# Two mixture-of-experts stages: dispatch by slot tables, and bodies of three and of two blocks

### What is the reference?

```python
# stage 2: 8 experts, hidden 512, each node goes to its best two, summed unweighted
_, idx = top_k(x @ Wg + bg, 2)
mask = one_hot(idx, 8).sum(axis=-2)
h = gelu(einsum('td,edh->teh', xf, W1) + b1)
y = einsum('teh,ehd->ted', h, W2) + b2
out = einsum('ted,te->td', y, mask)
# stage 6: 16 experts, hidden 512, best two, weighted by a softmax of the two scores
topk_vals, topk_idx = top_k(x @ gate_w + gate_b, 2)
w = softmax(topk_vals)
h = relu(einsum('bsh,ehf->bsef', x, w1) + b1)
moe = sum(w[..., None] * take((einsum('bsef,efh->bseh', h, w2) + b2), topk_idx), axis=2)
y = layernorm(x + moe) * gamma + beta
```

### Which lines change?

Normalised rows are stored to DRAM in node order as they are made. VectorE builds, with ten one-hot products on TensorE, two tables of 128 rows by one column a block: which node each slot holds, and to which row its output goes. Before each block VectorE copies one column of either table to a fixed place (`staged`); GpSimd gathers the block's tokens with one indirect DMA and scatters its outputs with another, straight to rows ordered by node. The collection is plain DMAs from two queues. An expert may own no block. The loop runs bodies of three and then one to three bodies of two, so that their sum is the number of blocks. The expert biases' product goes behind the loop, the transposed counts of the edge matrices behind the first mixture's routing, and zeroing the slots is gone.

```diff
     v, pe, act, pool, sp = nc.vector, nc.tensor, nc.scalar, nc.gpsimd, nc.sync
     tables = [nc.dram_tensor(f"relation_table{layer}", (R * N, D), F32).ap() for layer in range(2)]
 
-    slots = {tag: nc.dram_tensor(tag + "slots", (MAXB * BS, D), F32).ap() for tag in ("moe0_", "moe2_")}
-
+    token_rows = {tag: nc.dram_tensor(tag + "token_rows", (N, D), F32).ap() for tag in ("moe0_", "moe2_")}
+    expert_rows = {tag: nc.dram_tensor(tag + "expert_rows", (2 * N + TABLE * BS, D), F32).ap() for tag in ("moe0_", "moe2_")}
 
     rows_by_leaf = nc.dram_tensor("rows_by_leaf", (N, D + 1), F32).ap()
...
                         n = layer * CH + c
                         sp.wait_ge(sem(f"gathered{n % LANES}"), 16 * (n // LANES + 1))
                         sp.sem_inc(sem("msg_landed"), 1)
-                        if c % 2 == 0 and c // 2 < MAXB:
-                            zero_block(("moe0_", "moe2_")[layer], c // 2)
...
-            def experts(tag, second, w1, w2, b2):
+            def experts(tag, second, fi, w1, w2, b2):
...
+                rows = token_rows[tag].rearrange("(t p) d -> p t d", p=P)
+
+                for t in range(NT):
+                    sp.wait_ge(sem("xn_ready"), NT * fi + t + 1)
+                    for p0, p1 in ((0, SPLIT), (SPLIT, P)):
+                        sp.dma_start(rows[p0:p1, t], XN[p0:p1, t, :]).then_inc(sem("rows_stored"), 16)
+                sp.dma_start(B2[0:(E2 if second else E0), :], a[b2]).then_inc(sem("b2_in"), 16)
                 sp.wait_ge(sem("routed"), second + 1)
-                sp.dma_start(B2[0:(E2 if second else E0), :], a[b2]).then_inc(sem("b2_in"), 16)
-                n, before = mixture_bodies(sp, second)
...
-                    load_w1(0)
-                    load_w1(1)
-                    load_tokens(0)
-                    load_tokens(1)
-                    load_w2(0)
-                    load_tokens(2)
-                    load_w1(2)
-                    load_w2(1)
-                    load_w2(2)
...
+                with sp.Fori(0, triples) as i:
+                    expert = [block_expert(sp, i * UB + b, second) for b in range(UB)]
+                    load_w1(i, 0, expert[0])
+                    load_w1(i, 1, expert[1])
+                    load_w2(i, 0, expert[0])
+                    sp.wait_ge(sem("x_block_in2"), (i + before[2]) * 16 + 16)
+                    sp.sem_inc(sem("seen"), 1)
+                    load_w1(i, 2, expert[2])
+                    load_w2(i, 1, expert[1])
+                    load_w2(i, 2, expert[2])
+                with sp.Fori(0, pairs) as i:
+                    expert = [block_expert(sp, triples * UB + (i * 2 + b), second) for b in range(2)]
+                    load_w1(triples + i, 0, expert[0])
+                    load_w1(triples + i, 1, expert[1])
+                    load_w2(triples + i, 0, expert[0])
+                    load_w2(triples + i, 1, expert[1])
+                collect_rows(sp, tag, triples, pairs, before, (0, 2, 4))
...
             def experts(tag, second):
 
-                pool.wait_ge(sem("slots_zeroed"), 2 * 16 * MAXB)
+                def gather(rows, b):
+                    pool.indirect_dma_start(
+                        out=XB[:, b, :], out_offset=None, in_=token_rows[tag],
+                        in_offset=bass.IndirectOffsetOnAxis(ap=rows, axis=0)).then_inc(sem(f"x_block_in{b}"), 16)
+
+                def scatter(b):
+                    pool.indirect_dma_start(
+                        out=expert_rows[tag], out_offset=bass.IndirectOffsetOnAxis(ap=staged[:, 1, b:b + 1], axis=0),
+                        in_=YB[:, b, :], in_offset=None).then_inc(sem(f"y_stored{b}"), 16)
+
+                pool.wait_ge(sem("rows_stored"), 2 * NT * 16 * (second + 1))
                 pool.wait_ge(sem("routed"), second + 1)
-                for k in range(2):
-                    for t in range(NT):
+                triples, pairs, before = mixture_bodies(pool, second)
+                pool.wait_ge(sem("block_tables"), second + 1)
+                if second:
+                    for b in range(2):
+                        pool.wait_ge(sem(f"x_block_in{b}"), before[b] * 16 + 16)
+                pool.sem_inc(sem("seen"), 1)
+                for b in range(UB):
+                    gather(token_of[:, b:b + 1], b)
+                if not second:
+                    for b in range(UB):
                         pool.indirect_dma_start(
-                            out=slots[tag], out_offset=bass.IndirectOffsetOnAxis(ap=slot[:, k, t:t + 1], axis=0),
-                            in_=XN[:, t, :], in_offset=None).then_inc(sem("dispatched"), 16)
-
-                n, before = mixture_bodies(pool, second)
+                            out=YB[:, b, :], out_offset=None, in_=token_rows[tag],
+                            in_offset=bass.IndirectOffsetOnAxis(ap=token_of[:, b:b + 1], axis=0)).then_inc(sem(f"y_stored{b}"), 16)
+                done = 2 * before[0] + before[2]
+
...
+                def gather_staged(block, b):
+
+                    pool.wait_ge(sem("index_staged"), block + done + 1)
+                    pool.sem_inc(sem("seen"), 1)
+                    gather(staged[:, 0, b:b + 1], b)
...
+                def scatter_staged(turn, b):
+
+                    pool.wait_ge(sem(f"y_out{b}"), turn + before[b] + 2)
+                    pool.sem_inc(sem("seen"), 1)
+                    scatter(b)
+
+                with pool.Fori(0, triples - 1) as i:
+                    for b in range(UB):
+                        gather_staged(i * UB + b, b)
+                    for b in range(UB):
+                        scatter_staged(i, b)
+                pool.wait_ge(sem("index_staged"), triples * UB + done)
+                pool.sem_inc(sem("seen"), 1)
+                for b in range(2):
+                    gather(staged[:, 0, b:b + 1], b)
                 for b in range(UB):
-                    pool.wait_ge(sem(f"y_stored{b}"), (n + before) * 16 + 16)
-                pool.sem_inc(sem("seen"), 1)
-                for t in range(NT):
-                    for k in range(2):
-                        pool.indirect_dma_start(
-                            out=YG[:, k, t, :], out_offset=None, in_=slots[tag],
-                            in_offset=bass.IndirectOffsetOnAxis(ap=slot[:, k, t:t + 1], axis=0)).then_inc(sem(f"collected{t}"), 16)
+                    scatter_staged(triples - 1, b)
+                with pool.Fori(0, pairs) as i:
+                    for b in range(2):
+                        gather_staged(triples * UB + (i * 2 + b), b)
+                    for b in range(2):
+                        scatter_staged(triples + i, b)
...
+
+                act.wait_ge(sem("bias_mm"), (NT + 1) * second + 1)
+                act.copy(GWT[0:ne, 0:500], PS[0:ne, 7, 0:500])
+                act.copy(GWT[0:ne, 500:N], PS[0:ne, 4, 0:P]).then_inc(sem("bias_operands"), 1)
+                if not second:
+                    transposed_counts()
...
@@ -994,9 +1067,6 @@
                 for t in range(NT):
                     last = rowprod(PS[0:P, 7, t * ne:t * ne + ne], wg, t)
                 last.then_inc(sem("route_mm"), 1)
-                if not second:
-                    transposed_counts()
-
                 pe.wait_ge(sem("chosen"), second + 1)
                 for t in range(NT):
                     dst = PS[0:P, 6, t * ne:t * ne + ne]
@@ -1006,6 +1076,20 @@
                 for t in range(NT):
                     last = pe.matmul(PS[0:P, 5, 0:ne], ones_b[0:P, 0:P], chosen[:, t, 0:ne], start=(t == 0), stop=(t == NT - 1), skip_group_check=True)
                 last.then_inc(sem("route_mm"), 1)
+
+                pe.wait_ge(sem("bias_operands"), 2 * second + 1)
+                for t in range(NT):
+                    last = pe.transpose(PS[0:ne, 7 if t < NT - 1 else 4, rows(t % 4)], GW[:, t, 0:ne], ident[0:P, 0:P])
+                last.then_inc(sem("bias_mm"), 1)
+                if not second:
+                    transposed_counts()
+
+                for i in range(2 * NT):
+                    pe.wait_ge(sem("slot_one_hots"), 2 * NT * second + i + 1)
+                    last = pe.matmul(PS[:, 5, 0:2 * TABLE], in_row[:, i, :], block_rows[:, i].rearrange("p j b -> p (j b)"),
+                                     start=(i == 0), stop=(i == 2 * NT - 1), skip_group_check=True)
+                last.then_inc(sem("table_mm"), 1)
+                pe.wait_ge(sem("bias_operands"), 2 * second + 2)
...
-                pe.wait_ge(sem("b2_in"), 16 * (second + 1))
-                for t in range(NT):
-                    last = pe.matmul(yslot(t, 5), GWT[0:ne, rows(t)], B2[0:ne, :], start=True, stop=True)
-                last.then_inc(sem("bias_mm"), 1)
-
-                pe.wait_ge(sem("bias_added"), second + 1)
...
+                    hidden(i, 1, i * UB + 1, UB)
+                    outputs(i, 0, i * UB)
+                    hidden(i, 2, i * UB + 2, UB)
+                    outputs(i, 1, i * UB + 1)
```

(205 more changed lines are left out.)

90 lines of the change are left out of this document (31 added, 59 removed).

### Where does the old version spend its time?

How to read it: one execution, slowest core, us unless ns; L and a number is a source line. 1 busy time by engine, 2 the same in 40 slices (tenths; PEclk the granted TensorE clock), 3 DMA queues, 4 the chain that set the end, 5 groups by cost and what they waited for, 6 DMA issues and landing times.

```text
span 1050.1 us, 17816 instructions
## 1 busy us (share of the span) xinstructions
PE 837.4 (80%) x4353; PEld 694.5 (66%) x4353; DVE 475.8 (45%) x1381; ACT 247.5 (24%) x715; POOL 264.9 (25%) x255
## 2 busy tenths in 40 slices
PE   4959999889999829946997686289943869899997
PEld 3748887767896718845874465178832656688886
DVE  5028653256555541125658435312226452255554
ACT  2315321279871203320012121023221111000000
POOL 2048877158887040031000000400030002000000
PEclk9969999999999858986998888589975969899999
DMA  6966656356543039930000000389930000599995
GB/s 185 221 171 170 159 133 155 99 139 177 128 112 86 8 90 311 310 114 24 1 1 1 0 1 1 113 292 320 326 105 19 1 0 24 176 295 303 307 314 176
DMA packets 121048, 146.15 MB, mean 139 GB/s; under 512 B 38330, under 2 KB 87161, under 8 KB 121005
## 3 DMA queue, kind: packets, MB, share of 16 engines
q1 hardware_dynamic: 66299, 82.34, 25.0%
q0 software_dynamic: 27104, 27.77, 11.3%
q10 hardware_dynamic: 27602, 35.54, 10.6%
HBM read 119.49 MB, written 25.88 MB: 138 GB/s over the span
## 4 chain that ended last, share of the span: by engine, by line
PE 58%; POOL 11%; DVE 10%; issue 7%; DMA 6%; ACT 3%; DVEq 3%; ACTq 1%; SPq 0%; POOLq 0%; PEldq 0%
PE PS L849 22%; POOL arena L576 7%; PE PS L1055 6%; PE PS L1044 6%; PE PS L895 5%; PE PS L905 4%; PE PS L1073 4%; POOL arena L555 2%; POOL moe_slots L545 2%; DMA relation_table<-arena 1%; DMA arena<-in_L_ffn_w2s 1%; PE PS L1272 1%; DVE bst L1368 1%; DMA moe_slots<-XN,slot 1%; PE PS L1151 1%
## 5 line engine op out<-in xcount | busy, mean ns | idle before, releaser
L576 POOL DMA_INDIRECT arena<-relation_table,GI x160 | 195.8, 1224 | 136.9 <-issue 136.9
L849 PE MATMUL PS<-arena,XT 128*125 128x256 f32 x768 | 172.7, 387 | 9.7 <-DMA arena<-in_L_ffn_w2s 5.0
L849 PEld LDWEIGHTS PS<-arena,XT 128*125 128x125 f32 x768 | 146.6, 192 | 35.3 <-issue 12.3
L895 PE MATMUL PS<-arena 125*125 125x313 bf16 x720 | 127.7, 305 | 8.9 <-ACT arena L671 6.1
L1533 DVE TENSOR_SCALAR arena<-io,EF 125x625 bf16<-125x625 f16 x180 | 78.2, 435 | 73.6 <-PE PS L905 31.3
L895 PEld LDWEIGHTS PS<-arena 125*125 125x125 bf16 x720 | 90.2, 138 | 29.9 <-ACT arena L671 12.6
L1984 DVE SCALAR_TENSOR_TENSOR arena<-PS,arena 125x256 f32<-125x256 f32 x152 | 73.7, 485 | 69.7 <-PE PS L849 64.8
L905 PE MATMUL PS<-arena 125*125 x360 | 100.3, 394 | 3.1 <-DVE arena L1539 1.9
L671 ACT ACTIVATE arena<-arena,WP 125x125 bf16<-125x125 f32 x270 | 84.8, 391 | 16.3 <-DVE arena L1535 14.9
L545 POOL DMA_INDIRECT moe_slots<-XN,slot x20 | 23.8, 1192 | 226.5 <-DVEq L1653 221.0
L1044 PE MATMUL PS<-arena 128*128 128x128 f32 x576 | 75.0, 286 | 5.2 <-DVE arena L1679 5.2
(11 more groups left out here) (381 smaller groups left out, 958.4 us busy)
## 6 DMA issues: line engine op xcount, KB each, us to landing
arena<-in_L_ffn_w SPq DMA_DIRECT2D x42, 512.0 KB, 6.1
arena<-in_L_ffn_w2s SPq DMA_DIRECT2D x76, 256.0 KB, 4.1
arena<-in_L_ffn_w2s ACTq DMA_DIRECT2D x76, 256.0 KB, 4.0
arena<-in_L_ffn_W SPq DMA_DIRECT2D x30, 512.0 KB, 5.4
relation_table<-arena ACTq DMA_DIRECT2D x40, 240.0 KB
moe_slots<-zrow SPq DMA_DIRECT2D x54, 128.0 KB
arena<-moe_slots SPq DMA_DIRECT2D x36, 128.0 KB, 4.2
moe_slots<-arena ACTq DMA_DIRECT2D x36, 128.0 KB, 5.5
```

The lines of the kernel that those rows point to most:

```text
L576: pool.indirect_dma_start(out=MSG[:, c, :], out_offset=None, in_=tables[layer], in_offset=bass.IndirectOffsetOnAxis(ap=GI[:, c:c + 1], axi ...
L849: last = pe.matmul(dst, XT[:, k, rows(t)], w[:, k, :] if n is None else w[:, k, n], start=start and k == 0, stop=stop_ and k == KD - 1, sk ...
L895: last = pe.matmul(PS[0:P, bank, 0:c1 - c0], OHB[:, b, i, 0:P], OHS[:, b, c0:c1], start=False, stop=False, skip_group_check=True)
```

### How fast was the old version?

| | |
|---|---|
| time, median of 3 (lowest to highest) | 1054.46 us (1050.37 to 1054.78) |
| the profiled execution's own time | 1051.87 us |
| its span | 1050.1 us |
| TensorE matmul busy in the span | 837.4 us (80%) |
| mean granted TensorE clock | 0.894 |
| TensorE busy, 375 to 395 us (dispatch of the first mixture) | 5.83 us of 20, clock 0.50 |
| TensorE busy, 395 to 460 us (its loop) | 61.52 us of 65, clock 0.95, DMA 0.86 busy |
| TensorE busy, 664 to 686 us (dispatch of the second) | 5.83 us of 22, clock 0.50 |
| TensorE busy, 687 to 772 us (its loop) | 81.82 us of 85, clock 0.98, DMA 0.92 busy |
| TensorE busy, 772 to 797 us (its collection) | 0.35 us of 25, clock 0.59 |

### Did it help?

Run time went down by 3.5%.

The changed kernel takes 1015.72 us (median of 4 runs, 1013.36 to 1020.66), the kernel before 1053.24 us beside it: a ratio of 0.9653, 95% interval 0.961 to 0.9696, 37.5 us faster. The profiled execution took 1013.36 us, its span is 1011.6.

The account below looks back on a forecast made before the run. TensorE was taken as nearly always busy in the loops but idle ahead of each during GpSimd's dispatch. Dispatches 14 + 16, padding 10, pair bodies -3, collections 4 sum to 41 us: 1013 us, 1003 to 1027 in 8 of 10 cases.

Parts of the forecast that it names:

- the dispatch: Ahead of each mixture's loop: TensorE idles while GpSimd dispatches; tables and one gather instead were to give 14 and 16 us.
- The 14: First mixture, ahead of the loop: tokens some 14 us earlier, with table steps and one gather replacing 19.6 us of scatters.
- The 16: Second mixture, ahead of the loop: about 16 us earlier, out of 23.4 us; first weights may land last.
- The table steps: Ahead of each loop: small VectorE steps building the tables take some 6 us, estimated from the routing's own steps.
- The earlier route: Routing ahead of each loop: transposed counts and softmax leave its path, 2 to 3 us each time.
- The gather: Ahead of each loop: one token gather lands about 4.1 us after its start, like the collection's last gather.
- The number of blocks: Both loops: rounding to threes and the minimum of one leave zero to two padding blocks each; 2.5 in all, 10 us.
- What the new loops cost: Both loops: a body of two has less to overlap; 1 us subtracted for each of about three, 3 us.
- The collection: After each loop: plain DMAs replace GpSimd's gathers, but the last scatter and VectorE's adds and norms remain; 2 us each time.
- The stretches outside the mixtures: Before, between and after the mixtures: the forecast's sum has no term for them.
- zeroing the slots was off the path: Zeroing, dropped by the change, was said to be off the path; no term in the sum.
- The way to end slower: Loops: gathers queue behind scatters on GpSimd, 12 bodies each wait some 5 us, giving 1080 us; slower had chance 0.04.

### Why the prediction came near, and where its steps missed

The forecast was 1013 us, 41 us less; measured are 1015.72 and 37.5. The main mechanism was right, but that the sum came so near is luck: by parts, the two dispatches were to give 30 us and gave 24.6, the loops 7 and 12.0, the collections 4 and 9.0, and the rest nothing, where 7.1 us were lost. (A block is 128 slots of one expert; a body is one turn of the loop, over three blocks or two.)

**Main cause: the dispatch.** The kernel stood still ahead of each loop while GpSimd issued ten scatters and they landed. Two small tables and one gather took their place, and the first expert product came 12.6 and 12.0 us earlier after the gate's product. With the ten scatters alone put back the kernel took 1041.73 us, 26.0 more, and that product moved back by 15.5 and 16.5 us. The mechanism was forecast; the sizes, 14 and 16 us, were too high.

The 14 is partly a slip in the sum. Its own terms, 19.6 us of dispatch less 6 for the table steps and 4.1 for the gather, plus 2 to 3 for a route known earlier, give about 12. The 16 counted 23.4 us of dispatch up to the first expert product, with 1.3 us of transposes that stay.

The steps show in the timelines. VectorE's last step for the slots in the kernel before, in the first mixture and in the second, and in the changed kernel the same step, GpSimd's first gather and, in the second mixture, the first transposes of tokens:

```profile
374.36 0.17 DVE L1652 CAST slot<-slotf 125x10 int32<-125x10 f32 x1
...
662.95 0.17 DVE L1652 CAST slot<-slotf 125x10 int32<-125x10 f32 x1
```

```profile
374.30 0.17 DVE L1755 CAST slot<-slotf 125x10 int32<-125x10 f32 x1
379.89 0.97 POOL L570 DMA_INDIRECT arena<-moe_token_rows,arena  x1 [37.13 <-DVEq L1774]
...
641.03 0.17 DVE L1755 CAST slot<-slotf 125x10 int32<-125x10 f32 x1
646.76 0.99 POOL L570 DMA_INDIRECT arena<-moe_token_rows,arena  x1 [201.59 <-DVEq L1774]
653.11 0.70 PE L1107 MATMUL PS<-ident,arena 128*128 128x128 f32 x2 [7.54 <-DMA arena<-moe_token_rows,arena]
```

The table steps, sized at 6 us, took 5.4 and 5.6 us from the slots to the gather. The earlier route, sized at 2 to 3 us each time, was worth 3.6 and 1.2 us, counted from the gate's product (at 357.00 and 647.65 us before, 360.56 and 626.89 after). The gather was sized at 4.1 us, by one that ran on idle DMA engines; it took 6.00 and about 6.4 us (646.76 to the first transpose at 653.11), while the first weights were loading. With the scatters put back, and the weights landed long before, the first mixture's took 3.87 us; with three more weight loads let ahead, the first mixture's first gather took about 8 us and its second 9.33. The Trainium skill, DMA: Bandwidth & Descriptors, section "Anatomy of one DMA", fits a DMA from GpSimd by about 2.0 us plus the bytes at 436 GB/s; for the gather's 128 KB that is, as an estimate, 2.3 us. The measured 3.87 to 9.33 us lie above it, and the more so the more weights were in flight; here the measured times decide.

**The number of blocks: undersized.** The step was that rounding to threes and the minimum of one block an expert leave zero to two spare blocks in each mixture, 2.5 in all. There were two and three. Rounding alone is bounded by two; the minimum adds a block for every expert without nodes, one at least in the second mixture. With only that minimum dropped in the kernel before, the second mixture went from 21 to 18 blocks and the kernel from 1054.56 to 1040.87 us. With the padding put back in the changed kernel it took 1038.52 us, 22.8 more.

**What the new loops cost: undersized.** 3 us were subtracted, 1 us for each of three bodies of two. There are five such bodies, and the three whose length can be read took 8.65 to 9.45 us against 8.02 for two thirds of an old body. In the second mixture a body of three takes 12.22 us instead of 12.03, and the first body took 17.7 us where before it took 13.8, since a W2 (the second of a block's two weight matrices) landed 12.90 us after its issue; with the weights not held behind the tokens that body took 13.5 us, but it began 1.8 us later. With the padding put back, so for the 15 and 21 blocks of before, the new loops take 160.6 us where the old ones took 147.8: 12.8 more. So the loops gained 12.0 us, where 7 were forecast: 24.8 for five blocks, less 12.8 given back.

**The collection: undersized.** 2 us each time were forecast, since VectorE's adds and norms remain; it was 4.8 and 4.2. They were not what bounded it: two gathers a tile from GpSimd came every 3.0 to 3.1 us, while VectorE alone needs 2.29 us a tile. With the gathers alone put back the kernel took 1023.62 us, 7.9 more, and the collections were 6.2 and 5.8 us longer. Less than that was won because the last store of an output is now GpSimd's, as the prediction said: it lands 3.7 us after the start of the last output copy, before it landed after 2.3.

**The stretches outside the mixtures: taken as zero, measured +7.1 us** between the two profiled executions, 3.6 ahead of the first mixture and 3.3 in the last stage. Over all traces the first stretch spans 357.0 to 358.8 us in two kernels built on before and 357.9 to 363.8 in five built on the changed one, the last stage 239.7 to 241.2 and 240.9 to 246.4. These ranges overlap; whether the change costs something there was not tried and stays open. That zeroing the slots was off the path fits: the stretch where it was dropped became no faster.

**The way to end slower** that was named, next gathers held behind this body's scatters in GpSimd's queue so that each body waits some 5 us for tokens, did not come: behind the first bodies TensorE waited for a gather once, for 1.52 us, in a body of two. With the padding put back its longest such waits were 1.92 and 2.69 us, for gathers of 7.05 and 7.87 us. Whether the scatters ahead of these gathers or the weights beside them made them late was not tried.

### What carries over to other kernels?

When a serial dispatch is replaced, size the new first load with everything that now starts beside it: here a gather sized at 4.1 us took 6.0 and 6.4, and a weight load 12.90, once the idle time was gone. Find out which rule makes the padding (a minimum for each owner, or rounding of the sum) before sizing it; here the minimum, one constant, was worth 13.7 us in the kernel before. And compare loops at equal work: the new loops took 12.0 us less in all, but with the blocks of before they took 12.8 us more.

### What was not expected of the hardware?

GpSimd's indirect DMAs of 125 rows in the mixtures, gathers and scatters, took 1.18 to 1.25 us of its time each (a few up to 1.44), those of 128 rows 0.94 to 1.01 us, with 0.30 us between two in a row in either case. The landing time of a 128 KB gather ranged from 2.7 us, with no weights on their way, to 9.33 us, with six weight loads issued around it. The Trainium skill, DMA: Bandwidth & Descriptors, section "SWDGE vs HWDGE vs iDMA", says that DMAs from GpSimd and those from SyncE sit in different queues inside each DMA engine, which takes turns between them; the traces agree at least that neither goes first: the gather and the weights each became late when more of the other was in flight.
